# A ring of four transposed contexts, read by the late one-head attention as well

**Profiler page.** One profiled execution on the slowest core, in us unless ns is written; L12 is line 12 of the kernel. 1 busy time (PEld: TensorE's weight loads), 2 busy tenths in 40 slices (PEclk: granted clock), 3 DMA queues, 4 the chain that ended last, 5 costly groups with the idle time before them and its releaser, 6 DMA issues.

```text
span 1092.4 us, 17880 instructions
## 1 busy us (share of the span) xinstructions
PE 1028.8 (94%) x6322; PEld 700.7 (64%) x6322; DVE 648.0 (59%) x2246; ACT 510.6 (47%) x1091; POOL 221.6 (20%) x314
## 2 busy tenths in 40 slices
PE   7799989888999999999999999999999999999988
PEld 6465664555567765766576756776666656666767
DVE  5433673747667574757657565766667555535553
ACT  1241643465247542574257533574366343765311
POOL 2210330304030221213030322113121112001200
PEclk8698999979999999999999999999999999999999
DMA  7335640324022220413031220412041003000000
GB/s 239 39 90 158 164 88 2 64 44 88 21 47 52 54 46 20 97 34 65 20 69 31 54 64 1 98 44 55 1 86 27 11 12 70 3 11 1 1 10 11
DMA packets 41719, 57.07 MB, mean 52 GB/s; under 512 B 4472, under 2 KB 37504, under 8 KB 38016
## 3 DMA queue, kind: packets, MB, share of 16 engines
q1 hardware_dynamic: 40240, 47.55, 20.5%
q10 hardware_dynamic: 1392, 8.38, 2.2%
HBM read 40.19 MB, written 13.89 MB: 50 GB/s over the span
## 4 chain that ended last, share of the span: by engine, by line
PE 80%; ACT 7%; DVE 4%; DMA 4%; issue 3%; SPq 1%; POOL 1%; ACTq 0%; DVEq 0%
PE bank L1623 11%; PE bank L1956 7%; PE bank L1474 6%; PE bank L1483 6%; PE bank L1683 6%; PE bank L1705 5%; PE bank L1740 4%; PE bank L1967 4%; PE bank L1595 4%; PE bank L1976 3%; PE bank L1734 2%; PE bank L1686 2%; PE bank L1492 2%; DMA QA<-negm 2%; PE bank L1917 1%
## 5 line engine op out<-in xcount | busy, mean ns | idle before, releaser
L864 ACT ACTIVATE PT<-bank 128x512 f32<-128x512 f32 x256 | 153.1, 598 | 196.3 <-PE bank L1686 132.3
L1623 PE MATMUL bank<-w,xhT 128*128 128x512 f32 x256 | 129.3, 611 | 0.0
L1683 PE MATMUL bank<-QA,KA 98*128 98x256 bf16 x512 | 116.1, 280 | 12.0 <-ACT PT L864 7.9
L1162 DVE CUSTOM_DVE_ANT_0 bank<-bank,maskb 128x256 f32<-128x256 f32 x256 | 102.3, 450 | 33.5 <-PE bank L1595 33.1
L1155 DVE TENSOR_REDUCE mx<-bank 128x2 f32<-128x512 f32 x128 | 83.7, 683 | 39.4 <-PE bank L1595 38.9
L1595 PE MATMUL bank<-KA,QA 96*128 96x256 bf16 x512 | 91.4, 280 | 9.5 <-DMA QA<-QA 5.1
L1207 DVE SCALAR_TENSOR_TENSOR x<-bank,one,x 128x256 f32<-128x256 f32 x128 | 61.8, 483 | 61.5 <-PE bank L1623 58.8
L1956 PE MATMUL bank<-xhBT,wi 128*128 128x256 f32 x336 | 87.6, 393 | 4.8 <-DVE hT L1459 4.6
L1683 PEld LDWEIGHTS bank<-QA,KA 98*128 98x128 bf16 x512 | 46.0, 100 | 69.2 <-ACT PT L864 37.0
L1705 PE MATMUL bank<-PT,vaug 128*32 128x256 f32 x1024 | 72.3, 392 | 3.0 <-ACT PT L864 3.0
L1956 PEld LDWEIGHTS bank<-xhBT,wi 128*128 128x128 f32 x336 | 60.2, 193 | 16.6 <-DVE hT L1459 7.0
(11 more groups left out here) (310 smaller groups left out, 2018.0 us busy)
## 6 DMA issues: line engine op xcount, KB each, us to landing
QA<-scratch SPq DMA_DIRECT2D x90, 128.0 KB, 4.3
scratch<-kparts SPq DMA_DIRECT2D x30, 192.0 KB, 2.3
KA<-scratch SPq DMA_DIRECT2D x15, 384.0 KB, 4.7
scratch<-qparts SPq DMA_DIRECT2D x30, 192.0 KB, 2.3
KA<-scratch SPq DMA_DIRECT2D x15, 256.0 KB, 5.4
wi<-ipack ACTq DMA_DIRECT2D x1, 2304.0 KB, 8.7
w<-pack ACTq DMA_DIRECT2D x1, 2169.0 KB, 14.1
xin<-x_in SPq DMA_DIRECT2D x8, 256.0 KB, 3.2
```

Of the source, the lines that this page charges most:

```text
L864: act.activation(PT[:, n % RING, :, :].rearrange("p t s -> p (t s)"), st_bank[:, :], ACT.Exp).then_inc(exp_s, 1)
L1162: last = dve.tensor_tensor_reduce(s, s, maskb[:, t, :], op0=ALU.add, op1=ALU.max, scale=1.0, scalar=-HUGE, accum_out=mx[:, i % 4, n % GH, ...
L1623: last = pe.matmul(bank[n % 2][:, :], xhT[:, kk, t * P:(t + 1) * P], W("exp0", KT)[:, kk, i * 512:(i + 1) * 512], start=(kk == 0), stop=(k ...
L1683: last = pe.matmul(st_bank[:, t * S:(t + 1) * S], KA[m][0:KM, v, t * P:(t + 1) * P], QA[m][0:KM, v, :], start=True, stop=(m == 0))
```

**Starting point.**

| what | value |
|---|---|
| time, median of 3 runs | 1091.79 us (1089.55 to 1096.09) |
| the profiled execution's own time | 1094.3 us |
| its span in the trace | 1092.4 us |
| TensorE (PE) busy | 1028.8 us, 94% of the span |
| VectorE (DVE) busy | 648.0 us, 59% |
| ScalarE (ACT) busy | 510.6 us, 47% |
| GpSimd (POOL) busy | 221.6 us, 20% |
| mean granted clock of TensorE | 0.972 of full speed |
| TensorE's share of the chain that ended last | 80% |

**Reference program.**

```python
x = x + mha(layernorm(x), ctx, ctx, L0 weights)            # 16 heads
x = x + top1_experts(layernorm(x))                         # 8 experts
x = x + masked_mha(layernorm(x), ctx, L1 weights)          # 16 heads
x = x + coupled_net(layernorm(x))                          # 3 cycles of a small net
x = x + linear_attention(layernorm(x), ctx, ctx, L2 weights)
x = x + top2_lora(layernorm(x))
# the late one-head attention, q = layernorm(x):
q = q @ Wq + bq; k = ctx @ Wk + bk; v = ctx @ Wv + bv
scores = q @ k.T / sqrt(16) + (1 - mask) * -10000
x = x + softmax(scores) @ v
x = x + silu_mlp(layernorm(x))                             # int8-like weights, hidden 768
```

**Change tried.** The ring of transposed contexts `ctxT` has four buffers instead of two; the fourth lies in the columns of the weight `wq3t`, which are read only at the beginning. The thread `b` projects from `ctxT` directly: its load of the context, its four transposes and the copy by ScalarE are gone, for each of batches 0 to 6. ScalarE's copy into a buffer of the ring waits for the last read of the batch four before it by the thread `b` (`r3_ps`), and for batch 3 for the last read of `wq3t` (`qk_ps`), where it waited for the second attention's values of the batch two before. For room, six small tiles of the linear attention move into `xh0T`. The strings of `TURNS` lose the letters of the steps that are gone (six `b` of the sync engine, seven of ScalarE and of TensorE) and keep the order of the others; they are left out here.

```diff
...
 HUGE = 3.0e38
+CTX = 4
 EARLY, LATE = 280, 240
...
     xhBT: object
-    ctxTB: object
     k3: object
...
         cin = sb("cin", [P, T, D])
-        ctxT = [sb(f"ctxT{i}", [P, KT, S]) for i in range(2)]
+        ctxT = [sb(f"ctxT{i}", [P, KT, S]) for i in range(CTX - 1)] + [W("wq3t", KT)]
         xh0 = sb("xh0", [P, T, D])
...
         vaug = [sb(f"vaug{m}", [P, T, H, 32]) for m in range(2)]
-        kz = sb("kz", [P, T, H])
         kh = sb("kh", [P, T, H])
-        AT = sb("AT", [P, KT, H])
-        ks = sb("ks", [1, H])
-        dg = sb("dg", [H, HD])
-        drep = sb("drep", [H, P])
-        sx = sb("sx", [P, KT, H])
-        kvm = xh0T[0:H, 0, :]
+        kvm, drep = xh0T[0:H, 0, :], xh0T[0:H, 1, 0:P]
+        dg, ks = xh0T[0:H, 1, P:P + HD], xh0T[0:1, 1, P + HD:P + HD + H]
+        sx, kz, AT = (xh0T[:, 1, at:at + KT * H].rearrange("p (k h) -> p k h", k=KT)
+                      for at in range(P + HD + H, S, KT * H))
         mm = sb("mm", [H, 4, D])
...
         xhBT = sb("xhBT", [P, KT, S])
-        cinB, ctxTB = xhB, xhBT
         hT = sb("hT", [P, HT, S])
...
         c_in_s = sem("c_in", 16)
-        cb_in_s = sem("cb_in", 16)
         m_in_s = sem("m_in", 16)
...
         qk_ps, qk_s = sem("qk_ps"), sem("qk_s")
-        cb_ps, cb_t = sem("cb_ps", 1), sem("cb_t", 1)
         k3_ps, k3_s, v3_ps, v3_s = (sem(n, 1) for n in ("k3_ps", "k3_s", "v3_ps", "v3_s"))
...
         stream = Lane(
-            t="b", batches=range(B - 1), parts=[(0, 0, T)], bank=[lb], xhB=xhB, xhBT=xhBT, ctxTB=ctxTB, k3=k3, v3=v3, xbB=xbB,
+            t="b", batches=range(B - 1), parts=[(0, 0, T)], bank=[lb], xhB=xhB, xhBT=xhBT, k3=k3, v3=v3, xbB=xbB,
             p3=p3, sg=sg, p3T=p3T, twT=twT, mrow=mrow, rs=rs, sc=sc, r1=r1, r2=r2, r3=r3, pick2=pick2, m1=m1, m2=m2, tw=tw,
-            s={"cb_ps": cb_ps, "cb_t": cb_t, "k3_ps": k3_ps, "k3_s": k3_s, "v3_ps": v3_ps, "v3_s": v3_s, "turnB_ps": turnB_ps,
+            s={"k3_ps": k3_ps, "k3_s": k3_s, "v3_ps": v3_ps, "v3_s": v3_s, "turnB_ps": turnB_ps,
                "turnB_s": turnB_s, "xbb_s": xbb_s, "xb_new": xb_new, "rk_ps": rk_ps, "rk_act": rk_act, "rk_dve": rk_dve,
...
             t="c", batches=[B - 1], parts=[(h, h, h + 1) for h in range(T)], bank=[pb, st_bank], xhB=xin[B % 2], xhBT=xh0T,
-            ctxTB=ctxT[(B - 1) % 2], k3=kf, v3=cin, xbB=xh0, p3=xh0, sg=ctxT[B % 2], p3T=ctxT[B % 2],
-            twT=ctxT[B % 2][0:E * R, 0, :], mrow=spare[0:1, 0, :],
+            k3=kf, v3=cin, xbB=xh0, p3=xh0, sg=ctxT[B % CTX], p3T=ctxT[B % CTX],
+            twT=ctxT[B % CTX][0:E * R, 0, :], mrow=spare[0:1, 0, :],
             s={**{name: last_did[who] for name, who in WHO.items()}, "m_in_s": last_mask_in}, **small_at)
...
             def rest():
-                sp.dma_start(cinB[:, :, :], rows(ctx_in, 0)).then_inc(cb_in_s, 16)
                 sp.dma_start(mrow[:, :], mask_in[0:1, :]).then_inc(m_in_s, 16)
...
                         sp.dma_start(mrow[:, :], mask_in[b + 1:b + 2, :]).then_inc(m_in_s, 16)
-                        yield
-                        sp.wait_ge(turnB_ps, nth(turnB_ps, b, 3))
-                        sp.dma_start(cinB[:, :, :], rows(ctx_in, b + 1)).then_inc(cb_in_s, 16)
                         yield
...
             def prepare(b):
-                if b >= 2:
-                    act.wait_ge(v_ps[1], nth(v_ps[1], b - 2, 1))
-                evac(ctxT[b % 2], pb if b else lb, ctx_ps, nth(ctx_ps, b, 1), ctx_t)
+                if b >= CTX:
+                    act.wait_ge(r3_ps, nth(r3_ps, b - CTX, 1))
+                elif b == CTX - 1:
+                    act.wait_ge(qk_ps, 2)
+                evac(ctxT[b % CTX], pb if b else lb, ctx_ps, nth(ctx_ps, b, 1), ctx_t)
                 yield
...
                 for b in L.batches:
-                    if L.t == "b":
-                        evac(ctxTB, lb, cb_ps, nth(cb_ps, b, 1), cb_t)
-                        yield
-                    else:
+                    if L.t == "c":
                         act.wait_ge(k_split[1], nth(k_split[1], b, 1))
...
                     for kk in range(KT):
-                        last = pe.matmul(pb[:, t * H:(t + 1) * H], ctxT[b % 2][:, kk, t * P:(t + 1) * P],
+                        last = pe.matmul(pb[:, t * H:(t + 1) * H], ctxT[b % CTX][:, kk, t * P:(t + 1) * P],
                                          W("ak", KT)[:, kk, :], start=(kk == 0), stop=(kk == KT - 1))
...
                 pe.wait_ge(ctx_t, nth(ctx_t, b, 1))
-                last = yield from project_T(kb, "wk0", ctxT[b % 2])
+                last = yield from project_T(kb, "wk0", ctxT[b % CTX])
                 last.then_inc(k_ps[0], 1)
...
                     pe.wait_ge(q_f[0], nth(q_f[0], b, 1))
-                last = yield from project(kb, "wv0", ctxT[b % 2])
+                last = yield from project(kb, "wv0", ctxT[b % CTX])
                 last.then_inc(v_ps[0], 1)
...
                     pe.wait_ge(v_s[1], nth(v_s[1], b - 1, 1))
-                last = yield from project_T(pb, "wk1", ctxT[b % 2])
+                last = yield from project_T(pb, "wk1", ctxT[b % CTX])
                 last.then_inc(k_ps[1], 1)
...
                 pe.wait_ge(k_f[1], nth(k_f[1], b, 1))
-                last = yield from project(pb, "wv1", ctxT[b % 2])
+                last = yield from project(pb, "wv1", ctxT[b % CTX])
                 last.then_inc(v_ps[1], 1)
...
                     if L.t == "b":
-                        pe.wait_ge(cb_in_s, nth(cb_in_s, b, 16))
                         if b:
...
                             pe.wait_ge(qk_s, 2)
-                        transpose_all(lb, cinB).then_inc(cb_ps, 1)
-                        yield
-                        pe.wait_ge(cb_t, nth(cb_t, b, 1))
+                        pe.wait_ge(ctx_t, nth(ctx_t, b, 1))
                     else:
...
                         pe.wait_ge(third_act, nth(third_act, b, 3))
-                    last = yield from project_T(L.bank[0], "wk3t", L.ctxTB)
+                    last = yield from project_T(L.bank[0], "wk3t", ctxT[b % CTX])
                     last.then_inc(L.s["k3_ps"], 1)
...
                     pe.wait_ge(L.s["k3_s"], at(L, "k3_s", b, 1))
-                    last = yield from project(L.bank[0], "wv3", L.ctxTB)
+                    last = yield from project(L.bank[0], "wv3", ctxT[b % CTX])
                     last.then_inc(L.s["v3_ps"], 1)
...
                     for kk in range(KT):
-                        last = pe.matmul(L.bank[0][0:1, 0:S], ubq[:, kk:kk + 1], L.ctxTB[:, kk, :], start=(kk == 0), stop=(kk == KT - 1))
+                        last = pe.matmul(L.bank[0][0:1, 0:S], ubq[:, kk:kk + 1], ctxT[b % CTX][:, kk, :], start=(kk == 0), stop=(kk == KT - 1))
                     last.then_inc(L.s["r3_ps"], 1)
...
                     for h, lo, hi in L.parts:
```

More of the change, by code:

```diff
@@ L84 @@
     "sync":
-        "bpppppvvpvvpppppppppsvpsssvpppvvpppppvpppvvvppsvsssvppppvvppppvpvpppvvppbsssvsbpvpppvvpppvbpvpvpppvp"
-        "pbsssvsbpvpppvvpppvbpvpvpppvppbsssvsbpvpppvvpppvbpvpvpppvppbsssvsbpvpppvvppppvbvpvpppppvsbsssvvpbppp"
-        "vvpcvbvvvpppssssbvbvvvbbcc",
+        "bpppppvvpvvpppppppppsvpsssvpppvvpppppvpppvvvppsvsssvppppvvppppvpvpppvvppbsssvspvpppvvpppvbpvpvpppvpp"
+        "bsssvspvpppvvpppvbpvpvpppvppbsssvspvpppvvpppvbpvpvpppvppbsssvspvpppvvppppvbvpvpppppvsbsssvvppppvvpcv"
+        "bvvvpppssssbvvvvbbcc",
     "gpsimd":
@@ L91 @@
     "scalar":
[L92 to L100, removed]
+        "ppppppppppppvppvpvvvvpvvvvvvvvvvvvvvvvvvvpspssbspssbppbvvvvvbvbbbbbbbbbbbvbvvvvvbbbbvbvvvvvpvpvpvvvp"
+        "vpvvvvvpvsvvvvvvvvvvvvvvvvvvvvpassapavapavpvvvavvavvvvvapavavvvvvavpvpvvvavpavaavpvvvvvavavvvsvvpvbv"
+        "vbvvvpvvbvvvvvbsbsbapappvababvavvvbvavbvvvvvvbvavbpvvavavabvpvvvapvvaavaabvpvvvpavavvvvvvsvvbvpbvvvv"
+        "vvvpbvvvbsbsbapappvababvavvvbvavbvvvvvvbvavbpvvavavabvpvvvapvvaavaabvpvvvpavavvvvvvsvvbvpbvvvvvvvpbv"
+        "vvbsbsbapappvababvavvvbvavbvvvvvvbvavbpvvavavabvpvvvapvvaavaabvpvvvpavavvvvvsvvvbpvbvvvvpvbvvvvvbsbs"
+        "bapappvababvavvvvbvvvvvvbapvvvvvbavavbvavvvabpvpavpavaaavbvvpvsvavavvvvvvbvbvvvvvvvbvvvspvsbpabvbapv"
+        "pvvpvavbvavvbvvvapbpvvvvvbvvvavvavbavabvabaavasavavvvbvvavvavvvvvvbvvvbvsvvvsvbvvcbabbavaabavbvvvvba"
+        "vvavbvavvavabvvvvabvavbavavvavvvaabaaaaaabaaaabaaaaaaaaabaaaaaaaaaaabbaabaabcbcccbbbcbcbcccccccccccc"
+        "cccccccc",
     "vector":
@@ L113 @@
         "pwwppwwwwwwwpwwppppwwwwwwwwwwwwpwwwpwwpwwpwwsspwspswspvspsswwwwwswsvpwvwpvvspvsswwwswwvspvvvvspvvwww"
[L114 to L127, removed]
@@ L128 @@
-        "abvvbvasscvavsbbvsazzzzvvvvzbabavavvbbavvbabbvbabbvvvzzvzzzzzvzzvvbabababbbaazaaaazzaabaabaazzazzzza"
-        "aaaazzzzzaaazaabazbabaaaaaazaazaabazzzzbbzzzzzzazazzzbaabbzaazzzzzzzbzzcbbcccbbzbbzzzbbczzbbzccbbcbb"
-        "bbbbcczccczzzzzccczzzzzzzczzzccccczcccccccczcccczcccccccczzcccccc",
+        "wwwvwwwvvvvwwwvvwwvwwwvvvwwwvvwwvwvwpvwwwvvpwpwwwswssssssssssssssssspwwwbspssbbpssspssbsbvpssbssbpvs"
```

(16 more changed lines are left out.)

**Predicted.** The prediction took TensorE, its instructions in one fixed order, as the limit from 300 to 900 us. It summed 4.2 + 0.2 + 0.3 + 0.6 = 5.3 us off 1091.8, giving 1086.5 us, range 1082.5 to 1090.5.

**After the run.** About level: a run takes 0.45% less time than it did.

The changed kernel takes 1085.88 us (median of 15 runs, 1080.21 to 1094.51), the kernel before 1090.37 us in the runs beside it (1086.0 to 1096.86). The ratio is 0.9955 with a 95% interval of 0.9933 to 0.9977: faster by 0.45%, 4.9 us, and the interval runs from 2.5 to 7.3 us. The two profiled executions differ by the same amount, 1092.4 against 1087.5 us of span. That is a coincidence, as will be seen.

What follows compares the result with a forecast made beforehand.

Steps and rivals of the forecast that it cites:

- TensorE sets the time where the change acts: From 300 to 900 us TensorE is busy 584.7 of 600 us; time is won only where it gets less work.
- 4.2 us should come off nearly whole: 28 transposes leave TensorE, four for each of seven batches, 0.6 us a batch; nearly all 4.2 us was to be gained.
- 0.2 us of a wait for ScalarE's copy of the transposed context: The projection behind the transposes waits 0.2 us in all for the copied context; that was to go too.
- 0.6 us at the start, from the first load: The first 256 KB load, issued at 6 us, leaves a busy stretch; half of its 1.2 us counted as gain.
- 0.3 us from ScalarE: Seven ScalarE copies (4.1 us) go; of TensorE's 7.9 us wait for PT, 0.3 us was to be gained.
- The new waits are slack: ScalarE's context copy waits for the last read four batches before, which the fixed order puts well ahead; no cost counted.
- The clock as the way to a slower kernel: One more 30 us stretch at low clock would cost about 8 to 10 us, ending at 1096; slower had chance 0.06.

Runs made afterwards that it cites:

- the repeated runs: The changed kernel itself, with nothing altered, run again beside the kernels with parts put back: 1085.57 us, ratio 0.996 to the kernel before.

**Why the prediction was right in its total and wrong in its main term.**

The total, 1086.5 us, lies 0.6 us from the measured 1085.88, and the direction held. The sum promised 5.3 us from a start of 1091.8; beside the result the kernel before took 1090.37 us, so the medians lie 4.5 us apart. The terms behind the sum did not all hold.

- **TensorE sets the time where the change acts: right, and the main cause.** With the 28 transposes alone put back, and loads and copies still gone, the kernel took 1090.42 us, 0.9998 of the kernel before; at equal mean clock 2.1 of the 2.7 us that the change is worth were lost again (standard error 0.7). Most of the gain is work that left TensorE.
- **"4.2 us should come off nearly whole": wrong; this is the step that failed.** The 28 transposes that leave TensorE were priced at their busy time, because the engine had hardly a gap. In the traces the seven groups of four transposes, one a batch, were worth 1.5 us. A group fills only 0.44 to 0.53 us of the stream, as it overlaps the matmul behind it, and of that only what no wait takes up again is won. In five of seven a wait comes up behind: in batch 0 a wait of 0.57 us for VectorE's maxima swallows the group (0.00 us won), in batches 1 to 4 the next matmul is that of the coupled net, the small net of the fourth layer, whose operand ScalarE has not yet finished, and in batches 1 to 3 the scores behind it then wait for VectorE's maxima too (0.15 to 0.35 us won). In batch 5, where matmuls stood ready, the 0.44 us that the group filled were won in full, in batch 6 0.29 us. One transpose put back confirmed it: in batch 4 the next matmul then began 0.66 us behind the scores, against 0.63 us with none.
- **0.2 us of a wait for ScalarE's copy of the transposed context: the right wait, and too small.** It was worth about 0.75 us: 0.08 us in each of batches 1 to 3 and 0.50 us in batch 6, which stay won when the transposes are put back without the copy. The 0.2 us were the wait of a matmul in batch 6; the weight load ahead of it had waited 0.48 us.
- **0.6 us at the start, from the first load: not seen.** With all seven loads and copies put back, the second attention output came at 145.55 us, against 145.65 without them, in two executions with the same clock up to there.
- **0.3 us from ScalarE: not seen.** TensorE's waits for the softmax's output went from 7.9 to 7.4 us in the traces, but the run with the copies put back was 0.65 us ahead, not behind, by 538 us. At equal mean clock its runs lie 1.2 us above those of the changed kernel, with a standard error of 0.7, which alone would not exclude a small cost.
- **The new waits are slack: nothing in the traces speaks against it.** No wait of TensorE for a context grew: those behind its copy take 0.4 us in all, 0.7 us before.
- **The clock as the way to a slower kernel: the right concern, in the other direction.** At equal mean clock the change is worth 2.7 us (standard error 0.5), which agrees with the 2.3 us of the traces. In the means it gained 3.9 us (1086.21 us over 27 runs against 1090.12 over 51); the other 1.2 us come with a mean granted clock of 0.9779 against 0.9764, a difference of less than two standard errors, and whether the change has a part in it is not shown. So the total came out near by luck: a main term almost three times too large was made up for by the clock and the scatter of the runs.

**What to carry to other kernels.**

In an order that is fixed, work taken from the busiest engine is worth the stretch of the stream that it fills (here 0.44 to 0.53 us for a group that is busy for 0.60), less the wait that it was filling: look, at each place it leaves, at the next instruction and when its operands are ready, and at the waits of the weight loads as well as of the matmuls. A busy share of 97%, TensorE's from 300 to 900 us in the kernel before, does not answer that, since instructions that fill a wait count as busy too. And where one kernel's runs scatter by more than the effect, compare stretches between the same two instructions at the same granted clock, not spans.

**What was not expected of the hardware.**

The granted clock falls in the middle of a stretch in which TensorE is busy (3.66 of the 5 us before the fall shown here), and in one execution but not in the next of the same program. Two executions of the changed kernel, whose instructions and waits agree to 0.02 us for the 10 us before; start us, us, engine, line, and in brackets the idle time before. First the one of the first result:

```profile
472.53 0.60 PE L1780 MATMUL bank<-w,xhAT 64*128 64x1 f32 x4 [0.57 <-ACT xhAT L914]
473.06 0.61 PE L1584 MATMUL bank<-KA,QA 96*128 96x256 bf16 x4
474.44 0.39 PE L1672 MATMUL bank<-QA,KA 98*128 98x256 bf16 x2 [0.77 <-ACT PT L856]
474.76 1.90 PE L1694 MATMUL bank<-PT,vaug 128*32 128x256 f32 x16
476.59 0.61 PE L1672 MATMUL bank<-QA,KA 98*128 98x256 bf16 x2
...
480.67 1.13 PE L1729 MATMUL bank<-xhAT,w 128*128 128x256 f32 x4
```

Then the one of the repeated runs:

```profile
471.00 0.60 PE L1780 MATMUL bank<-w,xhAT 64*128 64x1 f32 x4 [0.57 <-ACT xhAT L914]
471.53 0.61 PE L1584 MATMUL bank<-KA,QA 96*128 96x256 bf16 x4
472.91 0.39 PE L1672 MATMUL bank<-QA,KA 98*128 98x256 bf16 x2 [0.77 <-ACT PT L856]
473.23 1.07 PE L1694 MATMUL bank<-PT,vaug 128*32 128x256 f32 x16
474.23 0.39 PE L1672 MATMUL bank<-QA,KA 98*128 98x256 bf16 x2
...
477.81 1.13 PE L1729 MATMUL bank<-xhAT,w 128*128 128x256 f32 x4
```

Both have the same two waits for ScalarE, 0.57 and 0.77 us. Behind them the same 16 matmuls take 1.83 us of the stream in the first and 1.00 in the second; by the last line the distance between the two has grown from 1.53 to 2.86 us. The granted clock was 0.59 from 475 to 479 us in the first, that is mostly the lower of its two levels (1.2 instead of 2.4 GHz), and 1.00 in the second. One such fall cost 1.3 us here, more than the change gains in any one batch. Over the 15 first runs of the changed kernel the mean granted clock went from 0.972 to 0.983 and the time from 1080.21 to 1094.51 us.

The Trainium skill, "TensorE: Matmul & The Clock Gate", section "What's actually happening", says that the clock is held back by default and released by activity, and that the same kernel runs cold for different numbers of matmuls in different runs. The traces agree with the second: with the same two waits the clock fell in one run of two. That it fell behind waits goes with the first, but no run here shows that the waits brought it down.
